# A selective state space on eight cores: channels across the partitions instead of channel-and-state pairs

**Profile.** One profiled execution on the slowest core, in us unless ns is written; L12 is line 12 of the kernel. 1 busy time (PEld: TensorE's weight loads), 2 busy tenths in 40 slices (PEclk: granted clock), 3 DMA queues, 4 the chain that ended last, 5 costly groups with the idle time before them and its releaser, 6 DMA issues. The chain is left out here.

```text
span 424.5 us, 4625 instructions; the slowest of 8 cores (404.7 to 424.5 us)
## 1 busy us (share of the span) xinstructions
PE 285.9 (67%) x1516; PEld 143.2 (34%) x1516; DVE 257.7 (61%) x571; ACT 183.9 (43%) x359; POOL 191.1 (45%) x150
## 2 busy tenths in 40 slices
PE   0981073199488587788899789993592658844337
PEld 0660031052132232233333547882251101122126
DVE  2547014067779769768645260499557499986640
ACT  1175014043143273474678143212288859945211
POOL 2602131129999999992000324320000969964403
PEclk9997568588579699999999899998587555555558
DMA  7997924685830008503000000000006240000000
GB/s 184 325 201 93 218 65 138 194 157 119 184 80 0 2 17 195 170 7 111 2 2 2 0 1 2 0 0 1 2 1 185 93 93 25 1 2 0 1 2 12
DMA packets 15781, 30.60 MB, mean 72 GB/s; under 512 B 2620, under 2 KB 11084, under 8 KB 15236
## 3 DMA queue, kind: packets, MB, share of 16 engines
q1 hardware_dynamic: 14660, 26.89, 26.4%
q10 hardware_dynamic: 1088, 3.33, 2.4%
HBM read 23.74 MB, written 6.53 MB: 71 GB/s over the span
## 5 line engine op out<-in xcount | busy, mean ns | idle before, releaser
L1223 DVE CUSTOM_DVE_ANT_0 psum<-psum,bias_q 128x640 f32<-128x640 f32 x80 | 65.4, 837 | 36.3 <-PE psum L229 36.2
L1322 ACT ACTIVATE arena<-psum 128x640 f32<-128x640 f32 x60 | 40.9, 703 | 38.7 <-DVE psum L1241 35.0
L229 PE MATMUL psum<-arena 114*128 114x512 bf16 (+1 forms) x160 | 39.0, 339 | 24.7 <-DMA arena<-qk_dram 18.0
L1701 DVE TENSOR_TENSOR_SCAN bias_q<-psum,bias_q 128x512 f32<-128x512 f32 (+1 forms) x64 | 49.2, 830 | 6.8 <-POOL bias_q L1417 6.6
L1474 PE MATMUL psum<-arena,sel_rep 96*128 96x512 bf16 (+1 forms) x128 | 41.5, 465 | 14.7 <-DVE bias_q L1701 9.1
L1167 PE MATMUL psum<-arena 114*128 114x128 bf16 (+3 forms) x152 | 34.7, 298 | 11.6 <-ACT arena L1322 7.5
L1241 DVE TENSOR_TENSOR psum<-psum,bias_k 128x384 f32<-128x384 f32 (+1 forms) x60 | 31.4, 528 | 15.0 <-PE psum L1167 14.9
L1607 ACT ACTIVATE psum<-psum,a_rep 128x512 f32<-128x512 f32 (+1 forms) x64 | 30.2, 503 | 22.4 <-PE psum L1474 22.4
L1417 POOL TENSOR_TENSOR bias_q<-bias_q,arena 128x512 f32<-128x512 f32 x28 | 34.6, 1264 | 5.3 <-ACT bias_q L1578 5.3
L211 POOL TENSOR_TENSOR arena<-arena 128x384 f32<-128x384 f32 (+2 forms) x24 | 15.9, 664 | 36.4 <-ACT arena L204 36.0
L1189 PE MATMUL psum<-arena 128*32 128x512 f32 (+1 forms) x240 | 29.6, 447 | 0.9 <-ACT y_ft L1322 0.9
(11 more groups left out here) (162 smaller groups left out, 606.7 us busy)
## 6 DMA issues: line engine op xcount, KB each, us to landing
bias_q<-skew_q SPq DMA_DIRECT2D x16, 192.0 KB, 5.0
bias_k<-skew_k SPq DMA_DIRECT2D x16, 144.0 KB, 5.3
arena<-in_x SPq DMA_DIRECT2D x4, 512.0 KB, 13.3
qk_dram<-arena SPq DMA_DIRECT2D x4, 480.0 KB, 7.3
arena<-qk_dram SPq DMA_DIRECT2D x8, 240.0 KB
dd_dram<-arena SPq DMA_DIRECT2D x4, 480.0 KB, 2.6
arena<-dd_dram SPq DMA_DIRECT2D x12, 160.0 KB, 3.6
arena<-qk_dram SPq DMA_DIRECT2D x8, 160.0 KB
```

What stands on the lines that cost most here:

```text
L229: last = pe.matmul(out[:, a:min(a + 512, n)], lhsT, rhs[:, a:min(a + 512, n)], start=start, stop=stop)
L1223: dve.tensor_tensor_reduce(out=slot(e)[:, 0:L], in0=slot(e)[:, 0:L], in1=bias_q[:, w0:w0 + L], scale=1.0, scalar=LOWEST, op0=ALU.add, op1= ...
L1322: act.activation(probs[n % NP][:, 0:tokens], slot(e)[:, 0:tokens], ACT.Exp).then_inc(exp_done, 1)
L1701: dve.tensor_tensor_scan(to, decay(u)[:, at], scan_input(u)[:, at], start, ALU.mult, ALU.add)\
```

**Timings so far.**

- time, median of 3 runs: 430.42 us (427.26 to 434.57)
- profiled execution, its own time: 426.31 us
- its span (core 3): 424.5 us
- spans of the even cores: 407.4, 405.3, 407.3, 404.7 us
- spans of the odd cores: 420.8, 424.5, 423.1, 423.5 us
- VectorE busy: 257.7 us (61%)
- TensorE busy: 285.9 us (67%)
- ScalarE busy: 183.9 us (43%)
- GpSimd busy: 191.1 us (45%)

**Reference program.**

```python
xz = x_in @ W_in
x, z = (xz[..., :D], xz[..., D:])
proj = x @ W_x
delta_raw = proj[..., :D]
B_ssm = proj[..., D:D + N]
C_ssm = proj[..., D + N:]
delta = jax.nn.softplus(delta_raw @ W_dt + b_dt)
A = -jnp.exp(A_log)
dA = jnp.exp(jnp.einsum('bld,dn->bldn', delta, A))
dBx = jnp.einsum('bld,bln->bldn', delta * x, B_ssm)

def step(h, inp):
    dA_t, dBx_t, C_t = inp
    h = dA_t * h + dBx_t
    y_t = jnp.einsum('bdn,bn->bd', h, C_t)
    return (h, y_t)
...
y = jnp.moveaxis(ys, 0, 1) + x * D_param
y = y * jax.nn.silu(z) @ W_out
```

**Patch.** A partition now holds one channel, and a unit is one state of 128 channels (four states to a unit for the 128 output tokens of an odd core); there are again 32 pairs of state and half of the channels. The decays are exponentials of delta itself, read from SBUF, with the rate of that state as scale for each partition. B and C, 32 rows, are projected three times over onto 96 rows, split into bf16 parts there, and TensorE spreads one row over the 128 partitions with a column of a 0/1 matrix; ScalarE copies B to SBUF where GpSimd is to read it, once for both halves of the channels, and every C. GpSimd and VectorE multiply delta * x by B. The states are summed by an fp32 matmul with the identity for each state, into a bank for each half. The round trip through DRAM is gone. The scans begin once the first 128 channels are ready; softplus of the second half runs on VectorE ahead of the fifth unit, its squares on ScalarE during the first four. The rates are loaded in a transposed layout, element by element.

```diff
+        by_channel = [(a_rep[:, c, :], bass.AP(t["a_log"].tensor, c * P // DG,
+                                               [[1, P // DG], [NS * E // DG, DG], [E // DG, NS]])) for c in range(KC)]
+        small_loads = [(bdt[:, :], t["bdt"]), (dparam[:, :], t["dparam"])]
...
+            for part in range(3):
+                rows = slice(part * 2 * NS, (part + 1) * 2 * NS)
+                pool.tensor_copy(prep["late"]["wxb"][:, :, rows], prep["late"]["wxbc"]).then_inc(padded, 1)
             pool.wait_ge(a_exp, 1)
-            pool.tensor_scalar(prep["a_rep"][:, :], prep["a_rep"][:, :], -1.0, None, ALU.mult).then_inc(padded, 1)
+            pool.tensor_scalar(prep["a_rep"][:, :, :], prep["a_rep"][:, :, :], -1.0, None, ALU.mult)\
+                .then_inc(padded, 1)
...
+    bc_rest, at = area(at, [L], parts=BC_ROWS)
+    bc_parts, at = area(at, [L], BF16, parts=BC_ROWS)
+    bc_mid, at = area(at, [L], BF16, parts=BC_ROWS)
...
+    N_DECAY, N_REP = 3, 2
+    banks = [psum[:, i * SLOT:(i + 1) * SLOT] for i in range(8)]
+    decay_banks, rep_banks, c_bank, sum_banks = banks[0:3], banks[3:5], banks[5], banks[6:8]
+    pack = SLOT // n_out
+    assert first_out in (0, SLOT) and tokens == first_out + n_out
+    singles, packs = [[n] for n in range(NS)], [list(range(n, n + pack)) for n in range(0, NS, pack)]
+    units = [(True, c, i) for c in range(KC) for i in range(NS)] if first_out else []
+    n_carried = len(units)
+    units += [(False, c, i) for c in range(KC) for i in range(len(packs))]
+    last_unit = len(units) - 1
...
+    def pooled(u):
+        carried, _, i = units[u]
+        return i % 8 != 7 if carried else i % 2 == (0 if first_out else 1)
+    by_pool = [u for u in range(len(units)) if pooled(u)]
+    by_dve = [u for u in range(len(units)) if not pooled(u)]
+    rep_units = [u for u in range(len(units)) if units[u][1] == 0 or not pooled(u)]
+    copied = [u for u in rep_units if pooled(u)]
+    c_units = [u for u in range(n_carried, len(units)) if units[u][1] == 0]
...
+    def times_b(eng, u, b):
+        x = dx[:, units[u][1], tokens_of(u)]
+        n = len(states_in(u))
+        if n == 1:
+            return eng.tensor_tensor(scan_input(u), b, x, ALU.mult)
+        by_state = [v.rearrange("p (g t) -> p g t", g=n) for v in (scan_input(u), b)]
+        return eng.tensor_tensor(by_state[0], by_state[1], x.unsqueeze(1).to_broadcast([P, n, n_out]), ALU.mult)
...
-        if pack == 1:
...
+    leading = ["u0", "bc", "x0", "x1", "u1"] if first_out else ["u0", "bc", "x0", "u1"]
+    during = {8: "z0", 10: "z1"} if first_out else {1: "x1", 8: "z0", 10: "z1"}
...
-            def expand(u, q, to):
-                for n, at in members(u):
-                    c, s, r = split(n)
-                    if n % per_chunk == 0:
-                        pe.wait_ge(stack_in[c], 96)
-                    last = pe.matmul(to[:, at], w["sel_rep"][:, s, :], dstack[0:96, c, q, r, tokens_of(u)],
-                                     start=True, stop=True)
+            def spread(u, first_row, to):
+                for n, at in pieces(u):
+                    row = first_row + n
+                    last = pe.matmul(to[:, at], pick[:, row:row + 1].to_broadcast([BC_ROWS, P]),
+                                     bc_parts[:, tokens_of(u)], start=True, stop=True)
                 return last
...
-                    for n, at in members(u):
-                        r = n % NR
-                        last = pe.matmul(sums[32 * r:32 * r + 32, :], w["sel_sum"][:, s, :], states_of(u, at),
-                                         start=s == 0, stop=s == SUB - 1)
...
+                for n, at in pieces(u):
+                    last = pe.matmul(sum_banks[c][:, 0:n_out], w["ident"][:, :], states_of(u)[:, at],
+                                     start=n == 0, stop=n == NS - 1)
...
+            AHEAD, BEHIND = 2, 3
+            n_rep = 0
+            for u in range(-AHEAD, len(units)):
+                if u >= 0 and u in during:
+                    project(during[u])
+                if u + AHEAD < len(units) and u + AHEAD in rep_units:
+                    spread_b(n_rep)
+                    n_rep += 1
+                if u + 1 in c_units:
+                    spread_c(c_units.index(u + 1))
+                if u - BEHIND >= n_carried:
+                    sum_states(u - BEHIND)
...
-            def high_part(c, q):
-                act.wait_ge(d_full, 2 * c + q + 1)
-                if c:
-                    act.wait_ge(parts_out[q], 16)
-                act.activation(dpart[:, q, 0, cols], source(c, q), ACT.Copy).then_inc(high_done, 1)
...
+            def decays(u):
+                _, c, _ = units[u]
+                if u >= N_DECAY:
+                    act.wait_ge(scan_done, scans_through(u - N_DECAY))
+                elif u == 1 and not first_out:
+                    act.wait_ge(x_taken, 1)
+                if u == 0:
+                    act.wait_ge(d_full, 1)
+                elif units[u][1:] == (1, 0):
+                    act.wait_ge(d_full, 3)
+                for n, at in pieces(u):
+                    act.activation(decay(u)[:, at], delta[:, c, tokens_of(u)], ACT.Exp,
+                                   scale=w["a_rep"][:, c, n:n + 1]).then_inc(decayed, 1)
+            def keep_b(u):
+                if u in copied:
+                    act.wait_ge(b_full, rep_units.index(u) + 1)
+                    act.activation(b_sb[copied.index(u)], rep_full(u), ACT.Copy).then_inc(b_kept, 1)
+            def keep_c(u):
+                if u in c_units:
+                    act.wait_ge(c_full, c_units.index(u) + 1)
+                    act.activation(c_sb[c_units.index(u)], c_bank, ACT.Copy).then_inc(c_kept, 1)
...
             take_abs(0)
             take_exp(0)
-            take_squares(0)
+            act.activation(bc_parts[:, cols], product(act, "bc", BC_ROWS), ACT.Copy).then_inc(bc_high, 1)
+            take_squares(0, range(n_sq))
             take_u(0)
-            take("x", 0, xs[:, 0, cols])
+            act.wait_ge(bc_rested, 1)
+            act.activation(bc_parts[middle, cols], bc_rest[middle, cols], ACT.Copy).then_inc(bc_ready, 1)
+            if "x1" in leading:
+                take_x1()
             take_abs(1)
-            high_part(0, 0)
-            take_exp(1)
-            high_part(0, 1)
-            for q in range(2):
-                mid_part(0, q)
-            take_u(1)
-            take_squares(1)
-            take("x", 1, xs[:, 1, cols])
-            take("b", 0, b_rep[:, cols])
-            for c in range(KC):
-                take_z(c)
-            take("c", 0, c_rep[:, out_cols])
-            invert(0)
-            for q in range(2):
-                high_part(1, q)
-            keep_input(0)
+            keep_b(0)
             for u in range(len(units)):
-                act.wait_ge(decay_ready, u + 1)
-                for n, at in members(u):
-                    c, s, r = split(n)
-                    gd = c * per_chunk + r * SUB + s
-                    act.activation(decay(u)[:, at], decay(u)[:, at], ACT.Exp, scale=w["a_rep"][:, gd:gd + 1])\
-                       .then_inc(decayed, 1)
-                keep_input(u + 1)
-                if u in (0, 1):
-                    mid_part(1, u)
-                elif u == 2:
-                    invert(1)
+                decays(u)
+                if u == 0:
+                    take_exp(1)
+                    take_u(1)
+                keep_b(u + 1)
+                keep_c(u)
+                if u < n_sq:
+                    take_squares(1, [u])
+                if u in during and during[u] == "x1":
+                    take_x1()
+                elif u in during:
+                    take_z(int(during[u][1]))
+                if u in (14, 15):
+                    invert(u - 14)
...
-            softplus(0)
-            delta_x(0)
-            for q in range(2):
-                first_rest(q)
-            for q in range(2):
-                dve.wait_ge(mid_done, q + 1)
-                dve.tensor_tensor(dpart[:, q, 2, cols], rest_of(0, q), dpart[:, q, 1, cols], ALU.subtract)\
-                   .then_inc(parts_done[0], 1)
-            softplus(1)
-            delta_x(1)
-            for c in range(KC):
-                dve.wait_ge(z_exp, c + 1)
-                dve.tensor_scalar(z_one[:, c, out_cols], z_e[:, c, out_cols], 1e30, 1.0, ALU.min, ALU.add)\
-                   .then_inc(z_one_done, 1)
-            silu_z(0)
...
+            softplus(0)
+            delta_x(0)
             input_of(0)
             for u in range(len(units)):
+                if u == 4:
+                    softplus(1)
+                elif u == 6:
+                    delta_x(1)
+                elif u in (12, 13):
+                    one_more(u - 12)
                 input_of(u + 1)
                 scans(u)
-                if u == 3:
-                    silu_z(1)
-                if u == n_carried + (groups // pack) // 2 + batch_units:
```

(129 more changed lines are left out.)

295 lines of the change are left out of this document (131 added, 164 removed).

**Outcome.** The kernel now needs 1.2% less time.

| | before | after |
|---|---|---|
| median of 8 runs | 428.43 us (427.24 to 434.57) | 423.6 us (421.94 to 427.98) |
| ratio | | 0.988, 95% interval 0.9841 to 0.9918 |
| span of the profiled execution | 424.5 us (core 3) | 420.1 us (core 5) |
| spans of the even cores | 407.4, 405.3, 407.3, 404.7 us | 410.8, 408.7, 412.6, 408.7 us |
| spans of the odd cores | 420.8, 424.5, 423.1, 423.5 us | 419.6, 419.8, 420.1, 417.3 us |

The kernel is 1.2% faster, some 5 us; the middle of the forecast was 9 us faster than this median of before, and its terms came to 12 us. The even cores were 3.4 to 5.3 us slower in the profiled execution and still don't matter. All that follows is about the odd cores. The medians and their extremes are over all executions; the ratios leave out those in which some cores had a lower granted clock than usual and took longer, which happens with every kernel here.

The account below looks back on a forecast made before the run. The prediction took an odd core to set the time, its state space bound by VectorE. Its terms, -10 + 5 + 3 - 5 - 5 = -12 us, with perhaps 1 us back, led to 419 us, range 411 to 428 us.

Parts of the forecast that it names:

- the 2% that it held more likely than not: Whole kernel: chance 0.66 for faster by over 2%, 0.28 for within 2%, 0.06 for slower by over 2%.
- The first scan 10 us earlier: Start of the odd cores' state space: without the trip through DRAM and the repeats, first scan near 322 us, 10 us earlier.
- The start of delta times x: Ahead of the first scan: the split of B and a copy push delta times x back to about 319 us.
- Softplus of the second half among the scans: VectorE's scans: softplus and delta times x of the second half, six passes of 0.83 us, move in, 5 us back.
- ScalarE's squares slow the first units by 3 us: First four units: decay, copy of B and square take ScalarE about 2.0 us a unit against 1.2 of scan, 3 more.
- GpSimd's waits shrink by 5: Scans: the 6.6 us that they waited for GpSimd's late inputs shrink by some 5 us.
- No waits in the output units: Output units: VectorE no longer waits for repeats, since decays need none; 5 us saved.
- The wider sums at the end: End of the state space: the wider identity sums give back perhaps 1 us.
- The way in which the kernel was to become slower: First half's 16 units stay near 2.0 us each, transposed load delays weights: 10 us and more back, about 433 us.

**Why the kernel got 1.2% faster, and where the forecast of 2 to 3% went wrong.**

**The main cause.** The gain is made in the output units of the odd cores, where four groups of 128 tokens are scanned at a time: 24.15 us before, 19.22 us after. The first scan of the stage, 6.5 us earlier, is more than used up by the 8.6 us that the scans of 512 tokens take longer. Before, TensorE issued the sum of a unit's states ahead of the repeats for the next decays, and stood up to 5.1 us in front of it until GpSimd had multiplied by C; VectorE then waited for the repeats, 6.3 us in all. The change meets this in two ways: it takes the decays off TensorE, and it issues the sums later. In the kernel before, issuing the sums two units later on the odd cores, and nothing else, removed all of these waits and brought the output units to 17.18 us and the kernel to 421.06 us, ratio 0.9815 (0.9734 to 0.9896), while the change has 0.988. In the changed kernel, issuing the sums two units earlier gave back about 3 of the 5 us (426.14 us, ratio 0.9954). The new layout has a share in the gain, since decays that bypass TensorE leave only 1.3 us of the waits even with early sums (output units of 20.68 us). But the order of the sums makes more than half of the gain, and alone was enough for all of it.

**The forecast, term by term.** The time lies within the forecast's range of 411 to 428 us. The gain does not reach the 2% that it held more likely than not. Each step has the right sign; these are their sizes and reasons.

- *The first scan 10 us earlier, since the trip through DRAM is gone.* It came 6.5 us earlier, and the trip was only one of two reasons. With the trip left out of the kernel before, and repeats made from a constant, the time stayed at 428.55 us, ratio 1.002, and the first scan at the same distance from ScalarE's first operation of the stage, 22.58 us instead of 22.59. Softplus and the bf16 parts of the second half of the channels stood ahead of it too, on ScalarE, VectorE and GpSimd. The trace before had shown it: the loads were done at 329.02 us and the first input copied at 330.24, and GpSimd was at the remainders of the second half until 330.81. In the changed kernel, which has no trip, putting the set-up of the second half ahead of the scans again brought that distance from 16.07 back to 23.05 us. So both had to go. For the trip these times show it; that the set-up alone would have gained little with the trip in place is read from the 0.6 us between 330.24 and 330.81, and no run tested it. The start of delta times x was forecast well (319 us against 318.7). The missing 3 us are TensorE's: the first row of B was to be spread at once, but stood behind two projections until 322.1 us.
- *Softplus of the second half among the scans costs 5 us.* It cost 7.4 us (6.68 and 0.72). Each of its four polynomial passes took 1.45 us there (5.78 us for four), where the same four take 3.40 us while GpSimd is idle, as the changed kernel with all of the set-up ahead of the scans showed. GpSimd's products ran meanwhile and suffered too: two took 3.07 us instead of some 2.5. The Trainium skill, in "SBUF — State Buffer", section "Who interferes with whom", says that a VectorE instruction with two inputs in SBUF contends with a GpSimd instruction that reads SBUF, and that one with a single SBUF input doesn't. The trace agrees on both: the scans, with one input in PSUM, stay at 1.20 us under the same products, and a pass over 128 columns with both inputs in SBUF took between 0.27 and 1.39 us.
- *ScalarE's squares slow the first units by 3 us, and GpSimd's waits shrink by 5.* The second part failed. Of the 6.6 us that the scans waited for GpSimd before, 3.87 stood ahead of the first scan and were already in the first term; they were counted twice. Inside the carried units the 2.70 us of before are gone, and 2.37 us came in their place (1.21, 0.57 and 0.59, at ScalarE's pace, which was to cost 3). Both parts together came to -0.3 us instead of -2.
- *No waits in the output units, 5 us.* Measured 4.93 us, the best term, but partly by luck. The forecast put it down to decays without repeats, and with early sums these do remove 4.9 of the 6.3 us of waits; the later sums, which it did not name, remove the rest, and the wider last sums take 2 us back.
- *The wider sums at the end, +1 us.* The last sums made VectorE wait 2.75 us instead of 0.78, so 2 us, and that is within the 4.93. They ran at a granted clock of 0.55; in the kernel without the logarithm passes of the second half they ran at 1.00, and VectorE waited 1.26 us. Nearly 1 us came back in the output product, whose four matmul instructions took 1.10 us at a granted clock of 1.00 instead of 2.05 us at 0.50. Over the output units ahead of it the granted clock was 0.68 instead of 0.50, so part of them ran at 2.4 GHz instead of 1.2, and TensorE was busy for 14.6 of 19.2 us instead of 10.4 of 24.2.

With the sizes measured, the forecast's terms come to -6.5 + 7.4 - 0.3 - 4.9 - 0.9 = -5.2 us. The remaining +1.4 us are the second half's part of silu (4.80 us for both halves, now all under GpSimd's products, where before 3.88 us for one stood among the scans), two small passes of 0.3 us together, and some tenths that no row names. The trace shows -3.8 in all.

The way in which the kernel was to become slower, ScalarE's copies and decays at 2.0 us a unit through all 16 units of the first half, did not come about: the first four scans follow each other at 1.8 to 2.4 us, and behind the softplus passes five take 5.87 us.

**What this says of the change.** Its first scan is early, but it pays for that with 7.4 us of VectorE among the scans, where VectorE is what paces: with the four logarithm passes left out the kernel took 417.0 us. From ScalarE's first operation to the end of the scans of 512 tokens it needs 70.25 us, where the kernel before needed 68.18. With all of the set-up ahead of the scans again it took 420.13 us, ratio 0.9789: the first scan 6.8 us later, the carried units 10.1 us shorter. VectorE spends nearly as long on the set-up there, 7.0 us. The gain is above all that ScalarE and GpSimd get ahead meanwhile, so that the waits of 2.4 us among the first scans are gone.

**What to carry to other kernels.**

An in-order engine that both feeds the next unit and finishes the last one should finish late: put the work that waits for the far end of the pipeline some units behind the work that others wait for. Before a detour is taken out, look at what else the waiting engine has to do first; here leaving out the trip through DRAM alone changed nothing, because the set-up of the second half ended only 0.6 us behind it. And moving a start up is worth no more than the waits that it takes off the engine that paces the loop: the work that it displaces is still paid for there, here with 7.4 us among the scans against 7.0 us ahead of them.

**What the runs showed of the hardware that was not expected.**

- VectorE's passes with both operands in SBUF pay for GpSimd's products: four passes of 640 columns took 5.78 us beside them and 3.40 us alone, and single ones up to 1.88 us instead of 0.82, while scans with one operand in PSUM stayed at 1.20 us. So the place of an operand can weigh more than the number of columns: a product of 128x512 with one operand in PSUM took 0.66 us in this loop, one of 128x128 with both in SBUF up to 1.39 us.
- The sum of a unit's states, eight matmul instructions of 128 columns in fp32, took 0.65 us in the kernel before, with a 32-column matrix and each of the four states into output partitions of its own, and 2.08 us at the start of the output units with the 128-column identity, both at a granted clock of 0.50; later in the same stretch, at 1.00, the latter took 1.16 us. The times with the identity are from the changed kernel with the sums issued earlier, whose sums stand apart:

```profile
382.87 2.08 PE L1532 MATMUL psum<-bias_q,ident 128*128 128x128 f32 x8 [1.47 <-POOL bias_q L1441]
...
391.25 1.16 PE L1532 MATMUL psum<-bias_q,ident 128*128 128x128 f32 x8 [0.93 <-POOL bias_q L1441]
```
